# Query projection and second-bias term moved into the routing stage, five attention sequences in front of the expert tiles

### Which function is being tuned?

```python
# x: (16, 512, 128) float32; 16 heads of 8; 32 experts, top 4; hidden width 128
x  = L0_attn_x
xn = _layernorm(x, axis=-1)
x  = x + attention(xn, W_qkv, W_out) + moe(xn, norm_scale, gate_w, gate_b, w1, b1, w2, b2)

# attention: causal linear attention, one head
q = (elu(q) + 1) * D ** -0.5 ; k = elu(k) + 1          # q, k, v = xn @ W_qkv.T
num[l] = sum_{m <= l} (q[l] . k[m]) v[m] ; den[l] = sum_{m <= l} q[l] . k[m]
out = (num / max(den, 1e-6)) @ W_out.T

# moe
t = _rmsnorm(xn, norm_scale)
g = t @ gate_w.T + gate_b
vals, idx = top_k(g, 4) ; w = softmax(vals)
combine = zeros((T, 32)).at[arange(T)[:, None], idx].add(w)
h  = swiglu(einsum('th,efh->tef', t, w1) + b1)
out = einsum('tef,ehf->th', h * combine[:, :, None], w2) + combine @ b2
```

### What was edited?

1. The q projection of each sequence is made in routing, one step after the transposed rows, written into the place in xc where the transposed combine weights were, and spilled with them; attention reads q from SBUF instead of from a PSUM bank.
2. The residual (x plus its normalised rows) and the product of combine weights and second bias are summed in PSUM in routing, by one 512-wide identity matmul, four transposing matmuls and one 512-wide bias matmul, and copied back by ScalarE. The ScalarE pass that made x plus its normalised rows, and the four bias matmuls in the output projection, are gone.
3. The first keys and values (sequence place 0) are projected while the last table is made. The attention order begins with sequences 14 and 15, and reads the first two from the xc buffers.
4. Five sequences of attention, not four, run in front of the tiles, eleven behind them.
5. Sequences 0 and 1 are weighed and added among the tiles of the second group (a row in every second tile), which frees two gather buffers, so seven sequences instead of five can be gathered before W is free. The order of gathers and of the final additions changes with it.

The diff, cut to its core:

```diff
-EARLY = 4
-APART = 2
+EARLY = 5
+ORDER = (SEQS - 2, SEQS - 1, *range(SEQS - 2))
+GATHER_ORDER = (*range(GSEQ), SEQS - 2, SEQS - 1, *range(GSEQ, SEQS - 2))
+FINISH_ORDER = (0, 1, 2, 3, 4, SEQS - 2, 5, SEQS - 1, *range(6, SEQS - 2))
+IN_TILES, AFTER = (0, 1), 17
+BUFFERS = (0, 1, 2, 3, 4, 0, 1, *range(5, 11), 2, 3, 4)
...
+        b2blk = rdT[:].rearrange("p (t e) -> p t e", t=TPS)
+        ct = [attT[:, u * P:(u + 1) * P] for u in range(SLOTS)]
...
-        TB, GB, CTB, RB = bank, [kvb[:, 0, :], kvb[:, 1, :]], bank4, [ob[:, 0, :], ob[:, 1, :]]
+        TB, GB, PQB, RESB = bank, [kvb[:, 0, :], kvb[:, 1, :]], bank4, [ob[:, 0, :], ob[:, 1, :]]
+        CTB, RB = [kvb[:, i, P:2 * P] for i in range(2)], [b[:, 0:P] for b in bank4]
...
 
-        def weighed_in(s):
-
-            k = 2 * (s - EARLY)
-            return range(max(min(k - 1, s - 1), 0), min(k + 1, s))
-
         def finished_in(s):
 
-            return weighed_in(s - 1)
+            return {8: (SEQS - 2, 5), 9: (SEQS - 1, 6)}.get(s, (s - 3,) if s > 4 else ())
+
+        def gathered_in(s):
+
+            j = GATHER_ORDER.index(s)
+            return BUFFERS[j], BUFFERS[:j].count(BUFFERS[j])
+
+        def in_tiles(n, every, count):
+
+            k, r = divmod(n - NT - AFTER, 2 * TPS * TOPK)
+            return [(IN_TILES[k], r // every)] if 0 <= k < len(IN_TILES) and r % every == 0 and r < count * every else []
...
             def store_xc(s, u):
-                sp.wait_ge(ct_ready, ready(s))
-                sp.dma_start(spill[ds(s * P, P), :], xc[u][:]).then_inc(spilled[u], 16)
+                sp.wait_ge(xnT_ready, ready(s))
+                sp.dma_start(spill[ds(s * P, P), 0:L], xc[u][:, 0:L]).then_inc(spilled[u], 16)
+                sp.wait_ge(pq_ready, ready(s))
+                sp.dma_start(spill[ds(s * P, P), L:SK], xc[u][:, L:SK]).then_inc(q_spilled[u], 16)
...
-            def load_xn(s, u):
-                if s >= APART + SLOTS:
-                    sp.wait_ge(kvp_done, s - 1)
-                sp.dma_start(xc[u][:, 0:L], spill[s * P:(s + 1) * P, 0:L]).then_inc(xc_loaded[u], 16)
-
-            def load_combine(s, u):
-                if s >= APART + SLOTS:
-                    sp.wait_ge(o_done, free(s))
-                sp.dma_start(xc[u][:, L:SK], spill[s * P:(s + 1) * P, L:SK]).then_inc(comb_loaded[u], 16)
+            def load_xn(p):
+                sp.wait_ge(kvp_done, p - 1)
+                sp.dma_start(xc[p % 2][:, 0:L], spill[ORDER[p] * P:(ORDER[p] + 1) * P, 0:L]).then_inc(xc_loaded[p % 2], 16)
+
+            def load_q(p):
+                sp.wait_ge(qf_ready, p - 1)
+                sp.dma_start(xc[p % 2][:, L:SK], spill[ORDER[p] * P:(ORDER[p] + 1) * P, L:SK]).then_inc(q_loaded[p % 2], 16)
 
...
-            for s in range(SEQS):
-                if s == EARLY:
-                    for i in range(BODIES - LAG, BODIES):
-                        move(None, (GROUPS - 1, i))
-                    for t in range(max(APART + SLOTS, EARLY + 2), EARLY + 3):
-                        load_xn(t, t % 2)
-                if s > APART and s >= EARLY and s + 1 < SEQS:
-                    load_combine(s + 1, (s + 1) % 2)
-                if s >= EARLY and s + 3 < SEQS:
-                    load_xn(s + 3, (s + 3) % 2)
-                for j in finished_in(s):
+            for i in range(BODIES - LAG, BODIES):
+                move(None, (GROUPS - 1, i))
+            for j in IN_TILES:
+                store_fin(j)
+            for p in range(EARLY, SEQS):
+                if p + 2 < SEQS:
+                    load_q(p + 2)
+                    load_xn(p + 2)
+                for j in finished_in(p):
                     store_fin(j)
-            for j in range(SEQS - 2, SEQS):
...
+                        pool.wait_ge(y_stored[q], 16 * (BODIES * (j // GSEQ + 1) + 1))
+                buf, lap = gathered_in(s)
+                if lap:
+                    last = max(i for i in range(j) if BUFFERS[i] == buf)
+                    pool.wait_ge(fin_step, (FINISH_ORDER.index(GATHER_ORDER[last]) + 1) * SUMS)
+                if buf == HELD:
                     pool.wait_ge(w_ready, TILES)
-                if s >= GATHERED:
-                    pool.wait_ge(fin_step, (s - GATHERED + 1) * SUMS)
                 pool.wait_ge(gidx_ready, (s + 1) * SEQ_PARTS)
                 for c in range(TPS * TOPK):
...
+            def projected_q(s, u):
+                act.wait_ge(pq_done, s + 1)
+                act.wait_ge(q_spilled[u], (s - u) * (16 // 2) + 16)
+                act.activation(xc[u][:, L:SK], PQB[u][:, :], ACT.Copy).then_inc(pq_ready, 1)
+
+            def residual(s, u):
+                act.wait_ge(res_done, s + 1)
+                act.activation(cols(xres, s, L), RESB[u], ACT.Copy).then_inc(res_ready, 1)
+
             def step(g, s, u, before, after):
 
+                if after:
+                    xn_T(s + 1, 1 - u)
+                act.wait_ge(d_ready, s + 1)
+                act.activation(ez[u][:, :, :], ex[u][:, :, :], ACT.Exp).then_inc(exp_ready, 1)
                 if after > 1:
                     act.wait_ge(tr_done, free(s + 2))
                     norm(xn[u], s + 2, NB, RSTD).then_inc(xn_ready, 1)
                 if after:
-                    xn_T(s + 1, 1 - u)
-                act.wait_ge(d_ready, s + 1)
-                act.activation(ez[u][:, :, :], ex[u][:, :, :], ACT.Exp).then_inc(exp_ready, 1)
-                if after:
+                    projected_q(s + 1, 1 - u)
                     norm(cols(xr, s + 1, L), s + 1, NBR, RR).then_inc(norm_done, 1)
-                    norm(cols(xres, s + 1, L), s + 1, NB, ONER)
+                if not (isinstance(s, int) and s == 0):
+                    residual(s - 1, 1 - u)
                 act.wait_ge(ct_done, ready(s))
-                act.activation(xc[u][:, L:SK], CTB[u][:, 0:P], ACT.Copy).then_inc(ct_ready, 1)
+                act.activation(ct[u], CTB[u][:, 0:P], ACT.Copy).then_inc(ct_ready, 1)
...
+
+                v, lap = gathered_in(s)
+                if n == 0:
+                    act.wait_ge(yg_loaded[v], (lap + 1) * (16 * TPS * TOPK))
+                row = yg[v][:, n * E:(n + 1) * E]
+                i = act.activation(row, row, ACT.Copy, scale=wts[:, ds(s * (TPS * TOPK) + n, 1)])
+                if n == TPS * TOPK - 1:
+                    i.then_inc(yg_weighed, 1)
+
             def weigh(s):
 
...
+                for j, r in in_tiles(n, 2, TPS * TOPK):
+                    weigh_row(j, r)
                 if n + AHEAD < TILES:
...
-                for j in weighed_in(s)[:1]:
+                for j in finished_in(s)[:1]:
                     weigh(j)
...
                     m = pe.matmul(GB[u][:, t * NE:(t + 1) * NE], xc[u][:, t * P:(t + 1) * P], gatew[:],
                                   start=True, stop=True)
                 m.then_inc(gate_done, 1)
+                pe.wait_ge(pq_ready, free(s))
+                pe.wait_ge(rank_read, free(s))
+                pe.matmul(PQB[u][:, :], prm[:, P_Q:P_Q + E], xc[u][:, 0:L], start=True, stop=True).then_inc(pq_done, 1)
+
+            def add_rows(s, u):
+
+                pe.wait_ge(res_ready, free(s))
+                pe.matmul(RESB[u], ident, cols(xres, s, L), start=True, stop=False, skip_group_check=True)
+                for t in range(TPS):
+                    m = pe.matmul(RESB[u][:, t * E:(t + 1) * E], xc[u][:, t * P:(t + 1) * P], ident, start=False,
+                                  stop=False, skip_group_check=True)
+                m.then_inc(rows_added, 1)
+
+            def add_bias(s, u):
+
+                pe.wait_ge(ct_ready, ready(s))
+                pe.matmul(RESB[u], ct[u], b2blk.rearrange("p t e -> p (t e)"), start=False, stop=True,
+                          skip_group_check=True).then_inc(res_done, 1)
 
             def step(g, s, u, before, after):
+                if not (isinstance(s, int) and s == 0):
+                    add_bias(s - 1, 1 - u)
+                add_rows(s, u)
+                if after:
+                    gate(s + 1, 1 - u)
                 if after > 1:
                     turn_xn(s + 2, u)
-                if after:
-                    gate(s + 1, 1 - u)
 
...
+                pe.wait_ge(pq_ready, ready(s))
                 pe.wait_ge(rank_read, free(s))
                 R = RB[u][:, 0:P].rearrange("p (t n) -> p t n", t=TPS)
                 pe.matmul(R, stri[:], mask[u][:, :, :], start=True, stop=False, skip_group_check=True)
             def tables(g):
                 pe.wait_ge(carry_ready, (g + 1) * GSEQ + 1 + g)
                 pe.wait_ge(rank_read, (g + 1) * GSEQ + SLOTS)
-                pe.matmul(RB[0][:, 0:NE], ones[:], carry[:], start=True, stop=True).then_inc(cnt_done, 1)
+                pe.matmul(TABB[:, 0:NE], ones[:], carry[:], start=True, stop=True).then_inc(cnt_done, 1)
+                if g:
+                    add_bias(SEQS - 1, 1)
+                    for b in range(2):
+                        project_kv(0, 0, b)
```

(158 more changed lines are left out.)

29 lines of the change are left out of this document (14 added, 15 removed).

### Where does the old version spend its time?

One profiled execution on the slowest core, in us unless ns is written; L12 is line 12 of the kernel. 1 busy time (PEld: TensorE's weight loads), 2 busy tenths in 40 slices (PEclk: granted clock), 3 DMA queues, 4 the chain that ended last, 5 costly groups with the idle time before them and its releaser, 6 DMA issues.

```text
span 777.3 us, 18799 instructions
## 1 busy us (share of the span) xinstructions
PE 664.2 (85%) x5286; PEld 590.9 (76%) x5286; DVE 664.3 (85%) x1810; ACT 525.1 (68%) x1451; POOL 517.5 (67%) x516
## 2 busy tenths in 40 slices
PE   0425555389998999999999999997999999999995
PEld 0324444278897889898898999996888888888894
DVE  5779999767776999999999988885789998888888
ACT  1748878226226998998899998996477755555553
POOL 0077777776777777776357777304777777777772
PEclk9999999999999999999999999998999999999999
DMA  7912345572125767776677777753223332322222
GB/s 251 355 69 102 116 159 183 213 245 71 62 71 181 223 217 229 215 224 215 199 206 221 228 221 224 212 173 116 66 75 100 98 95 81 82 79 82 66 69 62
DMA packets 99232, 119.63 MB, mean 154 GB/s; under 512 B 16704, under 2 KB 84416, under 8 KB 99008
## 3 DMA queue, kind: packets, MB, share of 16 engines
q1 hardware_dynamic: 82752, 84.90, 34.5%
q0 software_dynamic: 16384, 33.59, 14.3%
HBM read 58.39 MB, written 60.03 MB: 152 GB/s over the span
## 4 chain that ended last, share of the span: by engine, by line
PE 47%; POOL 23%; issue 7%; ACT 1%; DVE 1%; DMA 0%; POOLq 0%; ACTq 0%; DVEq 0%
POOL W L440 12%; PE ob L845 11%; PE kvb L835 11%; PE bank L838 11%; POOL xr L440 9%; PE bank L828 5%; PE bank L738 4%; POOL routing L440 2%; PE ob L754 1%; PE bank L728 1%; PE kvb L712 1%; PE bank L722 1%; ACT routing L552 1%; PE bank L763 1%; PE ob L781 0%
## 5 line engine op out<-in xcount | busy, mean ns | idle before, releaser
L422 POOL DMA_INDIRECT expert_rows<-xr,sidx x256 | 258.6, 1010 | 119.2 <-issue 81.9
L440 POOL DMA_INDIRECT xr<-expert_out,gidx x128 | 129.2, 1009 | 54.0 <-issue 38.7
L440 POOL DMA_INDIRECT W<-expert_out,gidx x96 | 97.0, 1010 | 64.5 <-ACT wslot L577 35.6
L845 PEld LDWEIGHTS ob<-wslot,tiles_c 128*128 128x128 f32 x768 | 110.5, 190 | 16.5 <-DVE tiles_c L1202 3.2
L845 PE MATMUL ob<-wslot,tiles_c 128*128 128x128 f32 x768 | 117.3, 275 | 0.0
L835 PE MATMUL kvb<-tiles_a,wslot 128*128 128x256 f32 x384 | 115.1, 382 | 0.9 <-issue 0.8
L1191 DVE TENSOR_SCALAR tiles_b<-kvb,wslot 128x256 f32<-128x256 f32 x192 | 92.7, 483 | 26.2 <-PE kvb L835 25.7
L838 PE MATMUL bank<-tiles_a,wslot 128*128 128x256 f32 x384 | 114.2, 379 | 0.0
L577 ACT ACTIVATE wslot<-W 128x386 f32 x192 | 100.2, 522 | 0.3 <-issue 0.3
L1194 DVE TENSOR_SCALAR tiles_c<-bank,wslot 128x256 f32<-128x256 f32 x192 | 92.8, 483 | 0.0
L583 ACT ACTIVATE tiles_a<-bank 128x256 f32<-128x256 f32 x192 | 73.5, 383 | 26.0 <-PE bank L838 17.3
(11 more groups left out here) (165 smaller groups left out, 1410.8 us busy)
## 6 DMA issues: line engine op xcount, KB each, us to landing
xin<-expert_rows SPq DMA_DIRECT2D x192, 128.0 KB
expert_out<-yo SPq DMA_DIRECT2D x192, 128.0 KB
expert_rows<-zeros SPq DMA_DIRECT2D x66, 128.0 KB, 17.8
W<-weights SPq DMA_DIRECT2D x1, 6176.0 KB, 18.0
spill<-xc SPq DMA_DIRECT2D x16, 320.0 KB, 2.2
expert_rows<-xr,sidx POOLq DMA_INDIRECT x256
out<-xres SPq DMA_DIRECT2D x16, 256.0 KB
xc<-spill SPq DMA_DIRECT2D x14, 256.0 KB
```

Source lines behind the costliest of these rows:

```text
L422: pool.indirect_dma_start(out=xs[g][:, :], out_offset=bass.IndirectOffsetOnAxis(ap=sidx[:, n:n + 1], axis=0), in_=xr[:, s * L + t * E:s * ...
L440: pool.indirect_dma_start(out=yg[s % GATHERED][:, c * E:(c + 1) * E], out_offset=None, in_=yd[s // GSEQ][:, :], in_offset=bass.IndirectOff ...
L845: m = pe.matmul(YB[q % 2][:, i * E:(i + 1) * E], hid[q % 2][:, i * P:(i + 1) * P], wslot[q][:, 2 * FF:2 * FF + E], start=True, stop=True)
```

### What were the times without the change?

| | us |
|---|---|
| median of three runs | 780.79 |
| lowest, highest | 778.36, 782.05 |
| profiled execution, its own time | 779.16 |
| its span in the profile | 777.3 |
| PE busy | 664.2 (85%) |
| DVE busy | 664.3 (85%) |
| ACT (ScalarE) busy | 525.1 (68%) |
| POOL (GpSimd) busy | 517.5 (67%) |

### Did it help?

The edit cost 2.9% of the run time.

| | before | after |
|---|---|---|
| median, us | 780.29 | 802.07 |
| lowest, highest | 778.36, 782.05 | 801.02, 806.39 |
| profiled execution: its time, its span | 779.16, 777.3 | 801.45, 799.6 |
| ratio after to before | | 1.0288, 95% interval 1.0268 to 1.0308 |

The change made the kernel 22 us slower. The prediction was 773 us, within 757 to 790, so the time lies outside the range and on the other side.

The account below looks back on a forecast made before the run. The prediction took PE to bound the last stage, then PE and DVE together, and PE to become routing's bound. Its terms, -36 + 9 + 4 + 18 + 3 - 6 = -8, gave 773 us, range 757 to 790.

Parts of the forecast that it names:

- the pitch of the last stage: Attention behind the tiles: twelve sequences at 18.8 us become eleven at 17.3, PE and DVE binding together; -36 us.
- The gathers: Last stage: 16 issues at 1.3 us, 21 us a sequence; nine sequences wait for W, 187 us, just inside 190.
- late gathers: End of the last stage: the last sequence's weighing and a late seventh gather cost about +4 us.
- the PE's own work would fill a step: Routing: added matmuls make PE the bound, some 8.0 us a step instead of 6.4, in some eleven steps; +18 us.
- The gap in front of the attention: Between routing and attention: the first keys and values move out of it; -6 us.
- five sequences in front: Attention in front of the tiles: five sequences at 17 us instead of four at 18.8; +9 us.
- the weighing among the tiles: Tiles: weighing 32 rows of 0.4 us while ScalarE is already 90% busy; +3 us.
- The slower one, 803 us: Routing steps stretch to 9.5 us, +34; gathers hold the last stage at 18.5 us a sequence, only -22; about 803 us.
- The faster one, 756 us: Routing stays bound by DVE and hides the added matmuls; the kernel takes near 756 us.

### Why was the prediction wrong?

**The main cause.** The change made the kernel 22 us slower, where 8 us faster was forecast. Routing became 20 us longer, the fifth sequence in front of the tiles cost 13 us, and the gap before the attention shrank by 8. The last stage, with one sequence less, should have given back 32 us and gave 2.6. It was eaten by one wait: in two sequences of attention DVE came to the additions of a gathered sequence before ScalarE had weighed its rows. DVE stood for 25.6 us in four waits, where before the change it had one such wait, of 0.9 us, and the two sequences took 33.4 and 34.7 us instead of 17.4. With only ScalarE's weighing moved earlier (the first set of a place to the end of the place before, the second from the end of its place to the start), they took 18.8 us each, the last stage became 30.3 us shorter than before the change, and the kernel fell from 802.07 to 773.85 us, below the 779.99 us of the kernel before on the same chip. So without this wait the change would have been a gain of 0.7% (0.6 to 0.9).

**The step that failed** is the pitch of the last stage, the 11 x 17.3 us behind the tiles. The forecast was that the bias matmuls and the q projection leave the PE's 18.8 us a sequence, that PE and DVE then bind together, and that all eleven sequences take 17.3 us. The price fits where nothing waits: undisturbed sequences take 17.4. Partly by luck: the PE was put at 16.7 us and DVE at 16.7, with 0.6 added for both being full, but from 700 to 740 us the PE is busy 39.92 of 40 us and DVE 36.78, so the PE alone binds, and the matmuls that left gave 1.4 us a sequence and not 2.1. What was missed stands in the diff. The kernel before weighed a sequence in one place of the order and added it in the next; the changed kernel does both in the same place. Where only one sequence is added, its four additions are the last four of eight slots, and ScalarE is done by then. In the two places with two sequences the additions fill all eight slots: the first is due right at the start, while ScalarE has just begun a weighing of 16 x 0.3 = 4.8 us, and the fifth is due in mid-sequence, while ScalarE weighs the second set only at the end of its own stream for that place. DVE's stream is in order, so the outer products behind the addition wait with it, then the PE. The Trainium skill, "TensorE: Matmul & The Clock Gate", says under "Architectural detail: the array is 16× 32×32, not 1× 128×128" that ScalarE and VectorE work strictly first in, first out, while TensorE's queue can pull weight loads forward. By that statement the outer products cannot pass the addition, and the trace agrees: PE idle 7.54 us before its next prefix matmuls, released by DVE.

**The clock made it dearer.** The PE idled, and from 620 to 700 us its granted clock was 0.83 and 0.79, where it had been 1.00 (2.4 GHz) in the 40 us before; single stretches ran at 1.2 GHz, eight records in 2.07 us instead of 1.05. With the weighing moved the clock is 1.00 from 620 to 700 us. The two places lost 30.4 us against the 18.8 us each of that run, and DVE's waits were 25.6 of them; how much of the other 4.8 us is the clock was not separated. The same page of the Trainium skill, section "What's actually happening", says the slow clock is the default and activity releases it; the trace agrees in that the eight slow records of 2.07 us come right after the PE's stand of 7.54 us.

**The gathers** were feared as what would take the gain back. In the changed kernel the hole hid them: GpSimd issued its last gather at 759.3 us, 40 us before the end, where before the change the last one was at 763.8, 13 us before the end. With the weighing moved earlier they do set the end: the last gather is issued at 758.1 us, 13 us before the end, ScalarE waits 3.9 us for its rows, and from the last state mask to the end it takes 25.7 us instead of 22.0: 3.7 more, where the forecast had put +4 for late gathers.

**Routing: right size by luck, wrong bound.** The forecast said that the PE's own work would fill a step: 3.4 us it had already, 4.1 us added, some 8.0 us with waits, +18 us in all. Routing grew by 19.9 us, but the PE was not full. Its stream of a step takes 5.4 us at the full clock (78.34 to 83.73 us), and then it idles 2.10 us for ScalarE. The 3.4 us were added to prices taken at the full clock, but the matmuls of routing ran at 1.2 GHz before the change (the last section): the same eight gate records that took 1.92 us take 0.98 in this step. The bound is a round trip: the bias matmul at the head of the PE's step waits for ScalarE's copy of the combine weights, which stands behind the copy of q (0.60 us), the normalised rows (1.64) and the residual copy (0.57), and the copy of q waits for the PE's q projection of the same step. At the full clock this gives 7.49 us against 6.43 before; five of the eleven steps had a stretch at the low clock and took 9.15. Eleven times 1.06 us and five times another 1.67 make the 20 us, so 8 of them are the clock, for which the forecast had no term. With the bias matmul moved behind the other matmuls of the step, all of them still made, the step took 6.55 us, all ten steps read were at the full clock, and the kernel took 785.21 us, 16.9 less. What bounds the step of 6.55 us was not tested.

**The rest of the sum** came out within 5 us a term. The gap in front of the attention shrank by 7.8 us (forecast 6), five sequences in front cost 13.2 us more than four (forecast 9, though 5 x 17 less 4 x 18.8 is 9.8), and the weighing among the tiles cost nothing that shows (forecast 3; the tiles took 298.7 us after 299.1).

**The two causes are separate.** With both moves the kernel takes 758.95 us, 2.5% under the kernel before: 28.2 and 16.9 us of the two moves alone against 43.1 together. Its expert tables are ready at 155.5 us, against 152.6 before the change, so the matmuls moved into routing then cost it 3 us and not 18. The idea of the change was worth some 21 us; two orders of instructions cost 43.

**The two other cases the prediction named.** The slower one, 803 us, came within 1 us of the measured time, but by another way, which is luck: it had put the loss on round trips in routing at 9.5 us a step and on gathers at 18.5 us a sequence. A round trip was there, but the step took 7.5 to 9.2 us, the longer ones by the clock, and the gathers were not the bound. The faster one, 756 us if routing hides the added matmuls, is close to what the kernel with both moves does.

### What carries over to other kernels?

When an engine's stream consumes what another makes, check for every place how far ahead the producer stands, above all in the irregular places where the work is doubled; an average of busy time does not show it. A wait on a side task (an addition to the output) in the stream that feeds the bounding engine is passed on to it: of DVE's 25.6 us the PE stood 24.5 before its next prefix matmuls, and the clock fell besides. Before pricing added matmuls by their work, follow the loop of semaphores through the step: moving one matmul behind the others of the PE's step was worth 16.9 us. And compare a granted clock of 1.00 with the length of the records under it before taking a price from them.

### What did the runs show of the hardware that was not expected?

The window view prints a granted clock of 1.00 for the whole of routing in the kernel before, and its matmuls did not run at it. The lines are: four transposing and eight gate records of a step, and all 64 transposing records (count, min/median/max ns), first of the kernel before, then of the changed kernel, in a step with the clock at 1.00; then the same four transposing records of the kernel without the residual rows, where the view gives 0.50.

```profile
105.47 1.12 PE L645 MATMUL bank<-cst,xn 128*128 128x128 f32 x4 [1.90 <-ACT xn L455]
106.97 1.92 PE L652 MATMUL kvb<-gatew,xc 128*128 128x32 f32 x8 [0.38 <-ACT xc L463]
L645 PE MATMUL bank<-cst,xn x64: 417/421/476, 19.9 to 131.9; 128*128 128x128 f32 x64
...
82.80 0.60 PE L679 MATMUL bank<-cst,xn 128*128 128x128 f32 x4
81.05 0.98 PE L686 MATMUL kvb<-gatew,xc 128*128 128x32 f32 x8
L679 PE MATMUL bank<-cst,xn x64: 272/273/476, 19.8 to 154.2; 128*128 128x128 f32 x64
...
121.19 1.06 PE L679 MATMUL bank<-cst,xn 128*128 128x128 f32 x4
```

No transposing record of the kernel before is shorter than 417 ns, where the changed kernel has a median of 273. So before the change routing ran at 1.2 GHz, from its first transposing record at 19.9 us to its last at 131.9. The view gives 0.50 for that kernel at 160 us for the first time; its 1.00 over routing is contradicted by the lengths of the records, and this document goes by the lengths.

Adding matmuls raised the clock. From 100 to 140 us the kernel before ran at the low level; with the residual rows left out the granted clock was 0.71, steps of 5.74 us alternating with steps of 8.0; with all the added matmuls 0.87, five steps in eleven slowed; and with the bias matmul moved, so that the PE stands 1.16 us at most in a step instead of 2.10, every step read ran at 1.00. Less work for the PE can mean a lower clock, and so less gain than the work taken out. What decides between the two levels was not tested.
